# Graph attention with layer norm on eight cores: the order of loads and block moves, of normalisation and masks, of evictions and exponentials, and the place of early V projections

### What is the reference?

```python
# x (128, 128, 512) f32, adj (128, 128, 128) int32, 16 heads of 32
q, k, v = heads(x @ Wq + bq), heads(x @ Wk + bk), heads(x @ Wv + bv)
scores = einsum('bhqd,bhkd->bhqk', q, k) / sqrt(32)
attn = softmax(where(adj[:, None] == 0, -inf, scores))
out = einsum('bhqk,bhkd->bhqd', attn, v)            # heads side by side again: 512 columns
y = x + out @ Wo + bo
result = (y - mean(y)) / sqrt(var(y) + 1e-5)        # over the 512 columns
```

### Which lines change?

On SP's queue, the adjacency load, the row load and the store of slot A's graph stand ahead of the block moves, the x loads between the two halves of the moves. GpSimd does the normalisation first, and the additions of bo and the masks at the end of the iteration. ScalarE evicts K ahead of all exponentials and Q ahead of the last four. V of graphs 4 to 7 is made in iterations 2 to 5 (it was 3, 4, 4 and 5). In iterations 2 to 5 the attention product is that of two steps before, placed ahead of fill A, K stands ahead of the scores in 3 to 5, and Q goes to a bank of its own, pT_bank[B]. For the last two steps the mask is made once more in plain order, and K is left in plain order, so that DVE's masked copy has no reordered output.

```diff
@@ -164,13 +164,15 @@
             r = u % KC
             if u < 2:
                 b = 2 * u + slot
+            elif u <= KC + 1:
+                b = u + 2 if slot == A else NB
             elif r == 0:
                 b = u + 1 + slot
             elif slot == A and r in (1, 3):
                 b = u + 1 + (r == 1)
             else:
                 return None
-            return b if KC <= b < NB or u < 2 else None
+            return b if b < NB else None
 
         def o_batch(u, slot):
 
@@ -213,7 +215,9 @@
             return slice(0, TOK) if half is None else slice(half * TOK // 2, (half + 1) * TOK // 2)
 
         def qk_bank(u, which):
-            return oy_bank if (u, which) == (0, Q) else kq_bank
+            if which == Q and u == 0:
+                return oy_bank
+            return pT_bank[B] if which == Q and 2 < u <= KC + 1 else kq_bank
 
         def row_slot(b):
             return b % ROW_SLOTS
@@ -310,26 +314,29 @@
                 load_adj(b)
             sp.dma_start(bo_all[:], bo.partition_broadcast(P)).then_inc(bo_loaded, 16)
             for u in range(1, NU):
+                if u >= KC and u + 4 < NB:
+                    load_adj(u + 4)
+                if 2 < u < FINAL - 1:
+                    load_rows(u + 1)
+                if o_batch(u - 1, A) is not None:
+                    store(o_batch(u - 1, A))
                 if u <= FIRST_T:
                     move_blocks(u - 1, 0)
+                for g, c in splits_x(u - 1):
+                    if c < 2:
+                        load_x(g, c + 2)
+                    elif g + 1 < NG:
+                        load_x(g + 1, c - 2)
+                if u <= FIRST_T:
                     move_blocks(u - 1, 1)
                 if u == 2:
                     for b in range(GB):
                         load_rows(b)
                     load_x(2, 0)
                     load_x(2, 1)
-                if u >= KC and u + 4 < NB:
-                    load_adj(u + 4)
-                for b in o_batches(u - 1):
-                    store(b)
-                for g, c in splits_x(u - 1):
-                    if c < 2:
-                        load_x(g, c + 2)
-                    elif g + 1 < NG:
-                        load_x(g + 1, c - 2)
-                if 2 < u < FINAL - 1:
-                    load_rows(u + 1)
-                elif u == FINAL:
+                if o_batch(u - 1, B) is not None:
+                    store(o_batch(u - 1, B))
+                if u == FINAL:
                     for b in range(FINAL, NB):
                         load_rows(b)
             store(FINAL - 1)
@@ -358,6 +365,13 @@
                 upto(pool, masked, KC * KC * (g - 1))
                 nc.gpsimd.tensor_scalar(mask_add[:, g % 2, i, :].rearrange("p (b r) -> p b r", r=BLK),
                                         adj_in[:, i, :].rearrange("p (r b) -> p b r", r=BLK), 0.0, MASKED,
+                                        ALU.is_equal, ALU.mult).then_inc(mask_ready, 1)
+
+            def plain_mask(i):
+
+                if i == 0:
+                    pool.wait_ge(masked, GB * (NU - KC))
+                nc.gpsimd.tensor_scalar(mask_add[:, NG % 2, i, :], adj_in[:, i, :], 0.0, MASKED,
                                         ALU.is_equal, ALU.mult).then_inc(mask_ready, 1)
 
             def normalise(u, i):
@@ -410,34 +424,41 @@
             for i in range(GB):
                 normalise(0, i)
             for u in range(1, LAST):
-                if o_batch(u - 1, B) is not None:
-                    inverse_deviation(o_batch(u - 1, B))
                 for g, c in splits_x(u - 1):
                     xT_low(g, c)
+                if u == 1:
+                    mask(GB)
                 if u == 2:
                     w_low(O, 0)
                     w_low(O, 1)
-                if u < KC:
-                    mask(u + GB - 1)
-                if u == KC - 1:
-                    mask(u + GB)
                 if u < FIRST_T:
                     normalise(u, 0)
-                if u >= KC and u + 4 < NB:
-                    mask(u + 4)
-                for b in o_batches(u + 1) if u < FIRST_T else ():
-                    add_bo(b)
-                if u == 2:
-                    w_low(O, 2)
+                if o_batch(u - 1, B) is not None:
+                    inverse_deviation(o_batch(u - 1, B))
                 if u < FIRST_T:
                     normalise(u, 1)
                 if u == 2:
-                    w_low(O, 3)
+                    w_low(O, 2)
                 if o_batch(u, A) is not None:
                     inverse_deviation(o_batch(u, A))
                 if u < FIRST_T:
                     normalise(u, 2)
+                if u == 2:
+                    w_low(O, 3)
+                if u < FIRST_T:
                     normalise(u, 3)
+                for b in o_batches(u + 1) if u < FIRST_T else ():
+                    add_bo(b)
+                if u == 2:
+                    mask(GB + 1)
+                    mask(GB + 2)
+                if u == 3:
+                    mask(GB + 3)
+                if u >= KC and u + 4 < NB:
+                    mask(u + 4)
+                if u == FINAL:
+                    for i in range(GB):
+                        plain_mask(i)
                 if u == FINAL + 1:
                     for b in range(FINAL - 1, NB):
                         add_bo(b)
@@ -462,9 +483,11 @@
                 c = u % KC
                 act.wait_ge(k_done, u + 1)
                 upto(act, scores_done, u - 1)
-                nc.scalar.activation(k_all[:, u % 2, :].rearrange("p (i b r) -> p i b r", i=GB, r=BLK),
-                                     kq_bank[:].rearrange("p (i r b) -> p i b r", i=GB, r=BLK),
-                                     ACT.Identity, bias=bias(K, c)).then_inc(k_ready, 1)
+                to, of = k_all[:, u % 2, :], kq_bank[:]
+                if u < FIRST_T:
+                    to = to.rearrange("p (i b r) -> p i b r", i=GB, r=BLK)
+                    of = of.rearrange("p (i r b) -> p i b r", i=GB, r=BLK)
+                nc.scalar.activation(to, of, ACT.Identity, bias=bias(K, c)).then_inc(k_ready, 1)
 
             def q_out(u):
                 c = u % KC
@@ -561,17 +584,17 @@
             for i in range(KC):
                 w_high(O, i)
             for u in range(2, LAST):
-                if u > 2:
+                if u > KC + 1:
                     oT_high(u - 2)
+                k_out(u + 1)
                 exps(u, 0)
-                k_out(u + 1)
                 exps(u, 1)
+                if u <= KC + 1:
+                    oT_high(u - 2)
                 evict_v(u, A)
-                if u == 2:
-                    oT_high(0)
                 exps(u, 2)
+                q_out(u + 1)
                 exps(u, 3)
-                q_out(u + 1)
                 for g, c in splits_x(u):
                     xT_high(g, c)
                 evict_v(u, B)
@@ -611,8 +634,8 @@
                                         ALU.subtract).then_inc(xT_lo_first, 1)
 
             def masked_scores(u, i):
-                g = u // KC
-                if u % KC == 0:
+                g = u // KC + (u >= FIRST_T)
+                if u % KC == 0 or u == FIRST_T:
                     dve.wait_ge(mask_ready, GB * g + i + 1)
                 dve.wait_ge(scores_done, u + 1)
                 if (u, i) == (0, 0):
@@ -621,13 +644,9 @@
                 if (u, i) == (1, 0):
                     dve.wait_ge(w_lo_ready[V], KC)
                 upto(dve, turned, GB * (u - 2) + i + 1)
-                target = probs[u % 2][:, heads(i), :]
-                target = (target.rearrange("p j (b r) -> p j b r", r=BLK) if u < FIRST_T
-                          else target.rearrange("p j (r b) -> p j b r", r=BLK))
-                nc.vector.tensor_tensor(target,
-                                        scores[:, :, i * S:(i + 1) * S].rearrange("p j (b r) -> p j b r", r=BLK),
-                                        mask_add[:, g % 2, i, :].rearrange("p (b r) -> p b r", r=BLK).unsqueeze(1)
-                                        .broadcast_to([P, HC, P // BLK, BLK]),
+                nc.vector.tensor_tensor(probs[u % 2][:, heads(i), :],
+                                        scores[:, :, i * S:(i + 1) * S],
+                                        mask_add[:, g % 2, i, :].unsqueeze(1).broadcast_to([P, HC, S]),
                                         ALU.add).then_inc(masked, 1)
 
             def maxima(u, i):
@@ -777,8 +796,8 @@
                 maxima(u, 3)
                 residual_of(u, A)
                 statistics_of(u, A)
-                if u == 2:
-                    oT_low(0)
+                if u <= KC + 1:
+                    oT_low(u - 2)
                 if u < FIRST_T:
                     inverse_sums(u, 1)
                     turn(u, 0)
@@ -864,15 +883,18 @@
                     last.then_inc(done, 1)
 
             def k_of(u):
-                if u == 1:
```

(26 more changed lines are left out.)

### Where does the old version spend its time?

The page is one execution under the profiler, slowest core; times in us unless marked ns, Lnnn a source line. Parts: engine busy times, 40 slices in busy tenths (PEclk is TensorE's granted clock), DMA queues, the critical chain, the costliest instruction groups (busy, mean ns, idle before and its releaser), DMA issues.

```text
span 258.6 us, 5409 instructions; the slowest of 8 cores (251.5 to 258.6 us)
## 1 busy us (share of the span) xinstructions
PE 231.6 (90%) x1860; PEld 184.7 (71%) x1860; DVE 188.7 (73%) x356; ACT 165.6 (64%) x624; POOL 119.1 (46%) x139
## 2 busy tenths in 40 slices
PE   6899998589899996975999999699999999988980
PEld 5678776378787875754788877578787878766860
DVE  2649899667756729669593936989696949999852
ACT  3668999829692936519468480937576755949322
POOL 1130738834428183944527446492627279102012
PEclk9999999979999999995899999799999999999996
DMA  6999340897374525483455352434456515220204
GB/s 155 296 313 309 87 104 3 177 263 171 86 139 105 113 75 111 115 193 90 166 122 174 81 136 59 113 107 103 145 124 208 158 32 106 56 81 6 78 3 164
DMA packets 27964, 33.14 MB, mean 128 GB/s; under 512 B 3232, under 2 KB 19616, under 8 KB 27936
## 3 DMA queue, kind: packets, MB, share of 16 engines
q1 hardware_dynamic: 27648, 32.26, 48.1%
q10 hardware_dynamic: 288, 0.52, 0.5%
HBM read 13.90 MB, written 4.19 MB: 70 GB/s over the span
## 4 chain that ended last, share of the span: by engine, by line
PE 34%; DVE 19%; issue 13%; POOL 10%; DMA 9%; ACT 9%; SPq 5%; ACTq 1%; DVEq 0%; POOLq 0%
PE kq_bank L839 14%; PE pT_bank L839 10%; DVE probs L627 8%; ACT probs L493 4%; SPq L267 4%; POOL probs L366 4%; DMA adj_in<-adj 4%; POOL rows L374 3%; DVE turned_probs L655 3%; PE scores L839 2%; PE oy_bank L932 2%; DMA probsT<-xT 2%; DMA x_raw<-xT 2%; PE scores L899 2%; DVE neg_max L636 2%
## 5 line engine op out<-in xcount | busy, mean ns | idle before, releaser
L493 ACT ACTIVATE probs<-probs,neg_max 128x128 f32<-128x128 f32 x256 | 99.2, 392 | 44.1 <-DVE neg_max L636 44.0
L366 POOL TENSOR_TENSOR probs<-probs,inv_sum 128x512 f32<-128x512 f32 x56 | 59.2, 1071 | 50.4 <-DVE inv_sum L648 50.4
L655 DVE STREAM_TRANSPOSE turned_probs<-probs 128x512 f32<-128x512 f32 x56 | 39.0, 698 | 34.9 <-POOL probs L366 31.9
L493 ACT ACTIVATION_READ_ACCUMULATOR probs<-probs,neg_max 128x1 f32 x256 | 48.8, 190 | 0.0
L627 DVE TENSOR_TENSOR probs<-scores,mask_add 128x512 f32<-128x512 f32 x64 | 46.2, 721 | 0.6 <-PE scores L899 0.6
L636 DVE TENSOR_REDUCE neg_max<-probs 128x4 f32<-128x512 f32 x64 | 43.9, 686 | 2.2
L839 PE MATMUL kq_bank<-xT_hi,wq_hi 128*128 128x512 f32 x60 | 25.4, 424 | 9.0 <-ACT k_all L465 9.0
L839 PE MATMUL kq_bank<-xT_hi,wk_hi 128*128 128x512 f32 x64 | 27.2, 426 | 2.0 <-DVE xT_lo L609 2.0
L839 PE MATMUL kq_bank<-xT_lo,wk_hi 128*128 128x512 f32 x64 | 25.3, 395 | 0.0
L839 PE MATMUL kq_bank<-xT_hi,wk_lo 128*128 128x512 f32 x64 | 25.0, 391 | 0.0
L839 PE MATMUL pT_bank<-wv_hi,xT_hi 128*128 128x512 f32 x64 | 24.9, 389 | 0.0
(11 more groups left out here) (119 smaller groups left out, 429.4 us busy)
## 6 DMA issues: line engine op xcount, KB each, us to landing
probsT<-turned_probs SPq DMA_DIRECT2D x112, 128.0 KB, 2.7
rows<-x SPq DMA_DIRECT2D x16, 256.0 KB, 4.0
result<-rows SPq DMA_DIRECT2D x14, 256.0 KB, 2.0
x_raw<-xT SPq DMA_DIRECT2D x8, 256.0 KB, 5.1
probsT<-xT SPq DMA_DIRECT2D x4, 256.0 KB, 5.9
adj_in<-adj SPq DMA_DIRECT2D x16, 64.0 KB, 4.9
probs<-Wv SPq DMA_DIRECT2D x4, 256.0 KB, 7.2
rows<-xT SPq DMA_DIRECT2D x4, 256.0 KB, 7.4
```

Source lines behind the costliest of these rows:

```text
L366: nc.gpsimd.tensor_tensor(probs[two][:, heads(i), :], probs[two][:, heads(i), :], inv_sum[:, two, heads(i)].unsqueeze(2).broadcast_to([P, ...
L493: last = nc.scalar.activation(probs[two][:, h, :], probs[two][:, h, :], ACT.Exp, bias=neg_max[:, two, h:h + 1], accum_out=exp_sum[:, two, ...
L655: nc.vector.transpose(turned_probs[:, half, :, i % 2, :, :].rearrange("p b j c -> p j b c"), probs[u % 2][:, heads(i), :].rearrange("p j ( ...
```

### What were the times without the change?

| | |
|---|---|
| median of three runs | 261.01 us |
| profiled execution | 260.36 us, span of its slowest core (core 5) 258.6 us |
| busy: TensorE, DVE, ScalarE, GpSimd | 231.6, 188.7, 165.6, 119.1 us (90, 73, 64, 46%) |
| mean granted TensorE clock of core 5 | 0.965 of full speed |
| chain of waits that ended last, by engine | PE 34%, DVE 19%, issue 13%, GpSimd 10%, DMA 9%, ScalarE 9%, SP's queue 5% |
| stretches of about one iteration, 3 to 13: length | 12.4, 15, 16, 17, 14, 15.5, 16, 12.7, 13.2, 13.3, 13.3 us (from 53.6 to 212 us) |
| TensorE alone, of the chain | 2.72 us for a projection, 1.10 scores, 1.01 attention product |
| DVE L627, masked copy out of PSUM | 64, mean 721 ns |
| ScalarE L493, exponential | 256, mean 392 ns, and 190 ns each for its sum |
| GpSimd L359 mask, L366 normalise, L374 add bo | mean 789, 1071, 1289 ns |
| block move (four per half step), issue to landing | 2.7 us; adjacency 4.9 us, rows 4.0 us |

### Faster or slower?

Change in run time: -8.3%.

The changed kernel took 239.04 us (four runs, 238.87 to 239.17) against 261.12 us (four runs; one in the chip's slower state took 275.57 us and is left out of the ratio, the others took 259.67 to 261.23): a ratio of 0.9171, 95% interval 0.9133 to 0.9209, 22 us less.

A forecast was written before the change was run, and what follows sets the result against it. Where the change acts first, iterations should be bound by TensorE but wait on a chain through load, mask and additions; ScalarE keeps them above 12 us. Gains 9 + 1 + 2 - 1.5 = 10.5 us give 250.5 us, range 244.5 to 257.5.

The forecast's parts named there:

- plain masks: Near the end: eight masked copies without reordered output save 3 us of DVE, and 2 us of time.
- Loads, masks and row additions off the path of the normalisation: Iterations 4, 5, 6, 8, 9: adjacency load, mask and row additions leave the chain ahead of DVE's transposes, gaining 9 us.
- the split by iterations: Gain of 1.5 to 2.5 us from each of iterations 4, 5, 6, 8 and 9; iterations 11 to 13 can't gain.
- the term of 9 us: Total gain in iterations 4, 5, 6, 8 and 9 from taking load, mask and additions off the chain.
- The floor of ScalarE: ScalarE's exponentials, evictions and splits keep an iteration above 12 us, so the gain is 9 us and not more.
- Spreading V: Puts V's matmuls where TensorE idles, a gain of 1 us; the first two iterations lose 5 us.
- K's eviction ahead of the exponentials: K evicted ahead of the first exponentials on ScalarE may cost 1.5 us.
- The feared loss: Later attention frees probsT late, 3 us waits in four iterations; exponentials delayed 1.3 us in ten: 274 us; slower chance 0.07.

### Why was the prediction wrong in its size, and right in its direction?

**The main cause.** The 22 us are time in which TensorE stood or ran slower, won mainly in two separate places. The larger is iterations 6 to 10: the new orders of SP's queue and of GpSimd won 12.2 us when put alone on the kernel before (262.15 to 249.93 us, ratio 0.9531), and all five iterations then took 13.26 us. The other is iterations 2 to 5: with V of graphs 4 to 7 and the attention products put back alone, the changed kernel took 245.80 instead of 239.04 us, 6.8 us more, all in those four iterations. ScalarE's places and the plain masks make up the rest, some 2 and 1.5 us.

**Loads, masks and row additions off the path of the normalisation: right in kind, too small.** The forecast took the adjacency load, the mask and the row additions for what held the normalisation, and gave 9 us for taking them off. They do stand on the chain of the kernel before: ahead of the stall of iteration 10 an adjacency load took 3.23 us and the row additions 2.48 us. Each of the two orders is needed: with GpSimd's put back alone the changed kernel took 244.38 us (5.3 more), with SP's alone 242.88 us (3.8 more).

The step that failed is the split by iterations, which made the term of 9 us too small. It gave 1.5 to 2.5 us to each of 4, 5, 6, 8 and 9, and nothing to 7 and 10, from windows that didn't begin at the scores. Cut there, iterations 4, 5, 8 and 9 were already at 13.2 to 13.3 us on the slowest core, and the loss stood in 6 (2.4 us), 7 (6.9) and 10 (4.1). All of these 13.4 us were won.

The forecast also left out two links that the chain had. One is the x load behind a store that waited for a late result: 5.39 us of DMA on the path in iteration 7, with ScalarE standing 6.5 us for it. The other is GpSimd's wait for DVE's mean and variance of a row, which stood ahead of its x split and of the normalisation: 44.5 us of waiting before and 10.2 us after. What each moved piece (mask, additions, the work behind that wait, each load) is worth by itself isn't shown, as no run moves one alone. The Trainium skill, "Perfetto Trace Analysis", section "Tensor Engine Instruction (MATMUL, LD_WEIGHTS)", has ScalarE, VectorE and GpSimd as strict FIFOs; the trace agrees, as the exponentials of iteration 7 stood behind an x split that had nothing to do with them.

**The floor of ScalarE: wrong.** The forecast held that exponentials, evictions and splits keep an iteration above 12 us, and so capped what an iteration could win. The changed kernel runs iterations 3 and 4 in 10.54 us each, with ScalarE busy for 8.58 and 8.90 us. Of iterations 2 to 14 only iteration 2 has more than 11 us of ScalarE (11.57 us).

**Spreading V: 1 us forecast, 6.8 us measured, together with the later attention product.** The term is too small. The forecast saw 5 us lost in the first two iterations and took 1 us of it for the matmuls put where TensorE idles; the attention product two steps behind it counted only as a risk. Iteration 2 before had 9.77 us of TensorE in 14.1 us, with 3.7 us of waits for block moves and 0.6 us for K's eviction. It takes 13.4 us both in the changed kernel and with V and attention put back, but in the changed kernel TensorE is busy throughout, with the attention product of two steps behind, which finds its blocks there, and with V of graph 4 and K of step 4, 5.4 us of work that no longer stands later. Less the one attention product of 1.0 us that it has given up, that is 4.4 of the 6.8 us. The other 2.4 us are iteration 3, which took 12.98 us behind the waits and 10.54 us without them, for the same products. These parts were put back together, so what the spread would be worth without the later attention product isn't shown.

**The clock.** Part of each gain is the clock, which the forecast saw in one place (a product of 5.45 us instead of 2.72, Q's, which it took for K's) and gave no term of its own. TensorE was busy for 231.6 us before and 224.8 us after with the same 1860 matmuls, so about 7 of the 22 us are matmuls that ran slower, and about 15 are time in which it stood (an estimate from the two profiles). In iterations 3, 7 and 10 before, behind or around a wait, the granted clock was 0.90, 0.83 and 0.90; with V put back it was 0.80 in iteration 3, which took 13.0 us for the products that take 10.54 us at the full clock. In the changed kernel every window from 39.8 to 205 us is at 1.00. Closest to a wait the clock is at its lower level: Q behind the wait of 4.07 us in iteration 7 had a granted clock of 0.51 from 119.0 to 124.4 us, and took twice as long. The Trainium skill, "TensorE: Matmul & The Clock Gate", section "What's actually happening", gives 1.2 GHz to an idle TensorE; the trace agrees, as behind that wait a product of 12 matmuls took 5.45 us against 2.72.

**K's eviction ahead of the exponentials: forecast at a loss of 1.5 us, measured at none.** ScalarE does stand for K's product now, but it stood for DVE's maxima before, so one wait has taken the other's place:

```profile
ACT probs L493 <- DVE neg_max L636: 44.0, 18, 6.0
...
ACT k_all L490 <- PE kq_bank L858: 31.8, 11, 3.4
...
ACT probs L516 <- DVE neg_max L655: 8.3, 5, 2.6
```

The first row is of the kernel before, the others of the changed one (engine and line, what it waited for, us in total, times, longest). Alone on the kernel before ScalarE's places changed nothing (ratio 0.9958); undone in the changed kernel they cost 2.3 us. K's eviction looked like the cause, since it ended TensorE's 9.0 us of waits, but it was the place where lateness came out: with K freed, the waits for block moves rose from 3.7 to 10.4 us.

**The plain masks: 2 us forecast, some 1.5 us measured.** DVE's 64 masked copies went from 46.2 to 43.1 us, the 3 us of DVE that were forecast, and the stretch from the last scores on from 33.4 to 31.9 us. It is 31.7 to 31.9 us in the four kernels with one part put back, which all have the plain masks, and 33.5 and 33.3 us in the two without them, the kernel before with only the orders of SP and GpSimd and with only ScalarE's places. The plain masks weren't taken out of the changed kernel alone, so their share is read from these traces.

**The feared loss did not come.** probsT freed later was to hold up block moves and the next transposes by 3 us in four iterations; DVE waited 1.6 us for moves in all.

### What carries over to other kernels?

Cut the profile at one fixed event of the pacing engine, here the start of the scores, before you share out a loss: windows placed by eye gave it to five iterations of which four had none, or nearly none. When a wait ends on one instruction, ask what made that one late: moving K's eviction alone only moved the wait, while reordering SP's queue and GpSimd, further up the chain, won 12.2 us. An iteration that must wait for its own softmax is best filled with work of later steps; to bound it, count what each engine does in that iteration, not in another.

### What did the runs show of the hardware that was not expected?

- Waits of TensorE of 1.7 to 4.1 us were followed by a further loss of 1 to 3 us at a lower clock. With SP's order put back, a wait of 1.83 us was followed by an iteration of 14.4 instead of 13.26 us at a granted clock of 0.91; with GpSimd's put back, one of 3.86 us by 14.5 us; with V put back, two of 2.03 and 1.63 us by 13.0 instead of 10.54 us at 0.80; in the kernel before, one of 4.07 us by a projection of 5.45 instead of 2.72 us. The gaps of 0.66 and 0.73 us with ScalarE's order put back left it at 1.00.
- In the profiled execution all eight cores had a mean granted clock of 0.990 to 0.996 while TensorE was busy for 95% of the span of the slowest, and in the other three runs 0.989 to 0.996: eight busy cores ran close to the full clock together here.
- A masked copy of 128x512 on DVE whose output is written in steps of four elements took 1.06 to 1.10 us, and the plain one 0.65 to 0.69 us.
